# Twelve of 64 multiplications of scan states move to GpSimd; roots, skip term and a copy move to ScalarE

### What is the reference?

```python
h = _layernorm(x) * (1 + ca) + sa                    # x: (8, 512, 256)
xs, z = split(h @ in_proj_w.T)                       # 512 channels each
xs = silu(conv4(xs) + conv_b)
dt_r, Bm, Cm = split(xs @ x_proj_w.T)                # 16, 16, 16
dt = softplus(dt_r @ dt_proj_w.T + dt_proj_b)
state = exp(dt * A) * state + dt * Bm * xs           # 512 channels x 16 states, along 512 tokens
y = (sum over 16 states of state * Cm) + D * xs
h = _ln(y * silu(z) @ out_proj_w.T + h)              # first inner norm
f = leaky_relu(h @ ffn_w1.T + ffn_b1) @ ffn_w2.T + ffn_b2
x = x + ga * _ln(f + h)                              # second inner norm
h = _layernorm(x) * (1 + cb) + sb                    # third norm; then gate, top 2 and the experts
```

### What was edited?

- Units 4, 5, 10 and 11 of blocks 0 and 2, and units 6 and 7 of blocks 1 and 3, are scanned from PSUM into a new SBUF tile `hp` (two pairs). GpSimd multiplies each pair by C in one instruction, in place, after the product `bx` of the unit six later; TensorE adds the two states five units late. VectorE multiplies the other 52.
- The root of each norm becomes Ln, Exp(-0.5 x) and a change of sign on ScalarE; GpSimd keeps one product.
- D * xs is written to `yg` by ScalarE, and VectorE adds `ysum` with a tensor_tensor.
- The copy of a sequence's modulation (128 x 4) goes from VectorE to ScalarE.
- `xs` has one buffer in place of two.
- The steps stand at other places in the tables of all four engines; the two Silus now follow each other after unit 51.

```diff
+NHP = 2
+ON_POOL = ((4, 10), (6,), (4, 10), (6,))
...
 
+POOL_PAIRS = [j * DS + st for j, starts in enumerate(ON_POOL) for st in starts]
+POOL_UNITS = {k for first in POOL_PAIRS for k in (first, first + 1)}
+VECTOR_UNITS = [k for k in range(UNITS) if k not in POOL_UNITS]
+POOL_LAG = 2 * NBX
+SUM_LAG = 5
+
+
+def vector_done(k):
+
+    s, at = divmod(k, UNITS)
+    return s * len(VECTOR_UNITS) + sum(u <= at for u in VECTOR_UNITS)
+
+
+def pool_done(k):
+
+    s, at = divmod(k, UNITS)
+    return s * len(POOL_PAIRS) + sum(first + 1 <= at for first in POOL_PAIRS)
+
+
+def summed_at(n):
+
+    late = [n - SUM_LAG + i for i in range(2)] if n - SUM_LAG in POOL_PAIRS else []
+    return ([] if n in POOL_UNITS else [n]) + late
+
+
+SUM_ORDER = [k for n in range(UNITS) for k in summed_at(n)]
+assert sorted(SUM_ORDER) == list(range(UNITS))
+assert [k // DS for k in SUM_ORDER] == sorted(k // DS for k in SUM_ORDER)
...
-        xs = sb("xs", [P, 2, JT, L])
+        xs = sb("xs", [P, JT, L])
...
+        hp = sb("hp", [P, NHP, 2, L])
...
-            def rsqrt(which, eps):
-
-                def widen(s):
-                    wait_apart(pool, mean_ready[which], s + 1, pool_set)
-                    nc.gpsimd.tensor_scalar(away[which][:, :], mv[which][:, :, 0], -1.0, None, ALU.mult)
-                    nc.gpsimd.tensor_scalar(var[which][:, :], mv[which][:, :, 1], eps, None,
-                                            ALU.add).then_inc(var_ready[which], 1)
-
-                def root(s):
-                    pool.wait_ge(var_ready[which], s + 1)
-                    nc.gpsimd.tensor_tensor(rstd[which][:, :], var[which][:, :], minus_half[:, :],
-                                            ALU.pow).then_inc(root_ready[which], 1)
-
-                def offset(s):
-                    wait_apart(pool, root_ready[which], s + 1, pool_set)
-                    nc.gpsimd.tensor_tensor(shift[which][:, :], away[which][:, :], rstd[which][:, :],
+            def offset(which):
+                def step(s):
+                    wait_apart(pool, less_ready[which], s + 1, pool_set)
+                    nc.gpsimd.tensor_tensor(shift[which][:, :], mv[which][:, :, 0], less[which][:, :],
                                             ALU.mult).then_inc(shift_ready[which], 1)
-
-                def step(s):
-                    widen(s)
-                    root(s)
-                    offset(s)
                 return step
...
-                    nc.gpsimd.tensor_tensor(u[:, j, :], dt[:, j, :], xs[:, s % 2, j, :], ALU.mult).then_inc(u_ready, 1)
+                    nc.gpsimd.tensor_tensor(u[:, j, :], dt[:, j, :], xs[:, j, :], ALU.mult).then_inc(u_ready, 1)
...
                 wait(pool, scan_done, UNITS * s + 2 * (used_before(q, NBX, PAIRS) + 1))
                 nc.gpsimd.tensor_tensor(bx[:, q % NBX, :, :], u[:, j, :].unsqueeze(1).to_broadcast([P, 2, L]),
                                         b_bc[:, st:st + 2, :], ALU.mult).then_inc(bx_ready, 1)
+                if k - POOL_LAG in POOL_PAIRS:
+                    pair_times_c(s, k - POOL_LAG)
+
+            def pair_times_c(s, first):
+
+                at, st = POOL_PAIRS.index(first), first % DS
+                pool.wait_ge(scan_done, UNITS * s + first + 2)
+                both = hp[:, at % NHP, :, :]
+                nc.gpsimd.tensor_tensor(both, both, c_bc[:, st:st + 2, :], ALU.mult).then_inc(hp_ready, 1)
...
-                    front={26: [rsqrt("x", LN_EPS_OUT)], 63: [times_dt(0), times_dt(1)]},
-                    gates={22: [times_dt(2)], 36: [times_dt(3), gate_y(0)], 55: [gate_y(1)], 58: [gate_y(2)]},
-                    back={2: [gate_y(3)], 23: [rsqrt("1", LN_EPS_IN)], 40: [shift_x], 55: [rsqrt("2", LN_EPS_IN)], 57: [scale_n2, residual],
-                          60: [rsqrt("3", LN_EPS_OUT)], 62: [scale_n3], 63: [shift_n3]},
-                    tail={12: [scatter(0)], 23: [scatter(1)], 33: [scatter(2)], 49: [scatter(3)]},
+                    front={23: [offset("x")], 63: [times_dt(0), times_dt(1)]},
+                    gates={7: [times_dt(2)], 13: [times_dt(3)], 54: [gate_y(0)], 57: [gate_y(1)], 59: [gate_y(2)]},
+                    back={3: [gate_y(3)], 18: [offset("1")], 40: [shift_x], 51: [offset("2")], 52: [scale_n2], 53: [residual], 59: [offset("3")],
+                          62: [scale_n3], 63: [shift_n3]},
+                    tail={27: [scatter(0)], 32: [scatter(1)], 33: [scatter(2), scatter(3)]},
                     scan=products)
...
+            def next_modulation(s):
+                act.wait_ge(mod_copied, 2)
+                nc.scalar.activation(mod_now[:, :], mod_col[:, :, s], ACT.Identity,
+                                     bias=zero_bias[:, 0:1]).then_inc(mod_copied, 1)
+
...
-                        wait(act, u_ready, JT * (s - 1))
-                        wait(act, y_read, JT * (s - 1))
+                        wait(act, u_ready, JT * s)
+                        wait(act, xproj_full, s)
                     wait_apart(act, xin_full, JT * s + j + 1, consts_set)
-                    nc.scalar.activation(xs[:, s % 2, j, :], fp[j % 2][:, :], ACT.Identity,
+                    nc.scalar.activation(xs[:, j, :], fp[j % 2][:, :], ACT.Identity,
...
+
+            def skip(j):
+                def step(s):
+                    if j == 0:
+                        wait(act, out_full, 2 * s)
+                    nc.scalar.activation(yg[:, j, :], xs[:, j, :], ACT.Identity, scale=d_skip[:, j:j + 1],
+                                         bias=zero_bias[:, 0:1]).then_inc(skip_ready, 1)
+                return step
...
+            def root(which, eps):
+                def step(s):
+                    act.wait_ge(mean_ready[which], s + 1)
+                    nc.scalar.activation(log_var[which][:, :], mv[which][:, :, 1], ACT.Ln,
+                                         bias=eps[:, 0:1]).then_inc(log_var_ready[which], 1)
+                    act.wait_ge(log_var_ready[which], s + 1)
+                    nc.scalar.activation(rstd[which][:, :], log_var[which][:, :], ACT.Exp, scale=-0.5,
+                                         bias=zero_bias[:, 0:1]).then_inc(root_ready[which], 1)
+                    act.wait_ge(root_ready[which], s + 1)
+                    nc.scalar.activation(less[which][:, :], rstd[which][:, :], ACT.Identity, scale=-1.0,
+                                         bias=zero_bias[:, 0:1]).then_inc(less_ready[which], 1)
+                return step
 
...
-                wait(act, hc_ready, UNITS * s + used_before(k, NSS, UNITS) + 1)
+                held = used_before(k, NSS, UNITS)
+                if held % UNITS in POOL_UNITS:
+                    wait(act, scan_done, UNITS * s + held + 1)
+                else:
+                    wait(act, hc_ready, len(VECTOR_UNITS) * s + vector_done(held))
                 nc.scalar.activation(ss[k % NSS][:, :], dt[:, j, :], ACT.Exp, scale=a_neg[:, j, st:st + 1],
                                      bias=zero_bias[:, 0:1]).then_inc(exp_done, 1)
...
-                           47: [tap(3)], 51: [silu_x], 56: [copy_xdbl], 58: [dt_abs(0), dt_relu(0), dt_exp(0)], 59: [dt_log(0)],
-                           15: [copy_z(0)], 22: [copy_z(1)], 23: [copy_res(0), copy_res(1)], 25: [copy_z(2)], 26: [copy_z(3)], 30: [silu_z]},
+                    front={13: [next_modulation], 21: [root("x", eps_out)], 24: [nx[0]], 26: [nx[1], nx[2], nx[3]], 30: [hidden(0), hidden(1)],
+                           32: [tap(0)], 33: [tap(1)], 45: [tap(2)], 50: [tap(3)], 51: [silu_x], 55: [copy_xdbl], 59: [dt_abs(0), dt_relu(0)],
+                           15: [copy_z(0)], 18: [skip(0)], 19: [skip(1), skip(2)], 20: [copy_z(1)], 21: [copy_res(0), copy_res(1)], 25: [skip(3)],
+                           26: [copy_z(2)], 27: [copy_z(3)], 51: [silu_z]},
...
-            def state_sum(s, k):
-
-                j, st = divmod(k, DS)
-                if st == 0:
-                    wait(pe, y_read, JT * s + j)
-                pe.wait_ge(hc_ready, UNITS * s + k + 1)
-                nc.tensor.matmul(ysum[:, :], ident[:, :], hc[:, k % NHC, :], start=(st == 0),
-                                 stop=(st == DS - 1)).then_inc(y_summed, 1)
+            def state_sum(s, n):
+
+                for k in summed_at(n):
+                    at = SUM_ORDER.index(k)
+                    j, st = divmod(at, DS)
+                    if st == 0:
+                        wait(pe, y_read, JT * s + j)
+                    if k in POOL_UNITS:
+                        pair = POOL_PAIRS.index(k - k % 2)
+                        pe.wait_ge(hp_ready, len(POOL_PAIRS) * s + pair + 1)
+                        state = hp[:, pair % NHP, k % 2, :]
+                    else:
+                        pe.wait_ge(hc_ready, len(VECTOR_UNITS) * s + vector_done(k))
+                        state = hc[:, VECTOR_UNITS.index(k) % NHC, :]
+                    nc.tensor.matmul(ysum[:, :], ident[:, :], state, start=(st == 0),
```

(104 more changed lines are left out.)

2 lines of the change are left out of this document (1 added, 1 removed).

### What did one profiled run look like?

How to read it: one execution, slowest core, us unless ns; L and a number is a source line. 1 busy time by engine, 2 the same in 40 slices (tenths; PEclk the granted TensorE clock), 3 DMA queues, 4 the chain that set the end, 5 groups by cost and what they waited for, 6 DMA issues and landing times. The chain is left out here.

```text
span 1897.8 us, 24295 instructions
## 1 busy us (share of the span) xinstructions
PE 1559.8 (82%) x6298; PEld 982.2 (52%) x6299; DVE 1340.9 (71%) x2211; ACT 906.3 (48%) x1590; POOL 1156.0 (61%) x774
## 2 busy tenths in 40 slices
PE   4576879888889788888888888864299999999997
PEld 2132434434344244343443333442299999999996
DVE  3599999899899899899989989941333333333332
ACT  2565575575565656647556556422033333333332
POOL 1465676686876866867767678743245455555543
PEclk9687899898889899888988989887599999999998
DMA  3400500500500500320240050051462222323222
GB/s 114 190 0 3 210 0 21 203 17 6 223 14 9 203 31 6 145 89 11 90 145 11 6 211 17 6 203 41 139 174 55 54 53 55 56 52 57 52 58 34
DMA packets 62782, 145.41 MB, mean 77 GB/s; under 512 B 11526, under 2 KB 43680, under 8 KB 54392
## 3 DMA queue, kind: packets, MB, share of 16 engines
q1 hardware_dynamic: 42600, 108.20, 15.4%
q0 software_dynamic: 20112, 36.46, 9.0%
HBM read 121.85 MB, written 23.84 MB: 77 GB/s over the span
## 5 line engine op out<-in xcount | busy, mean ns | idle before, releaser
L518 POOL TENSOR_TENSOR bx<-u,wide 128x1024 f32<-128x1024 f32 x256 | 600.8, 2355 | 234.4 <-DVE ss L1072 233.0
L1072 DVE TENSOR_TENSOR_SCAN ss<-ss,bx 128x512 f32<-128x512 f32 x512 | 624.8, 1220 | 39.6 <-ACT ss L691 27.8
L856 PE MATMUL ysum<-hc,ident 128*128 128x512 f32 x1024 | 548.7, 669 | 115.9 <-DVE hc L1080 73.6
L691 ACT ACTIVATE ss<-dt,zero_bias,a_neg 128x512 f32<-128x512 f32 x512 | 394.6, 778 | 370.4 <-DVE hc L1080 369.5
L856 PEld LDWEIGHTS ysum<-hc,ident 128*128 128x128 f32 x1024 | 202.2, 213 | 401.8 <-issue 205.8
L1080 DVE TENSOR_TENSOR hc<-ss,wide 128x512 f32<-128x512 f32 x512 | 350.2, 684 | 12.1 <-PE ysum L856 2.4
L1323 ACT ACTIVATE hidden<-up,b 128x128 f32<-128x128 f32 x568 | 177.8, 364 | 373.4 <-PE up L1349 373.4
L1292 POOL DMA_INDIRECT out<-result,tokens x71 | 147.9, 2083 | 204.8 <-DVE result L1413 200.0
L1349 PEld LDWEIGHTS up<-rows_t,w 128*128 128x128 f32 x2272 | 266.3, 193 | 4.7 <-DVE tokens L1390 1.1
L1349 PE MATMUL up<-rows_t,w 128*128 128x128 f32 x2272 | 266.7, 276 | 0.7 <-DVE tokens L1390 0.7
L1363 PE MATMUL down<-w_all,hidden 128*128 x1136 | 256.9, 379 | 0.0
(11 more groups left out here) (153 smaller groups left out, 1504.0 us busy)
## 6 DMA issues: line engine op xcount, KB each, us to landing
wide<-bc SPq DMA_DIRECT2D x64, 1024.0 KB, 6.8
rows<-region POOLq DMA_DIRECT2D x71, 129.0 KB, 3.4
wide<-in_w SPq DMA_DIRECT2D x8, 1024.0 KB, 12.7
w_all<-in_w SPq DMA_DIRECT2D x8, 1024.0 KB, 6.3
f<-in_x SPq DMA_DIRECT2D x8, 512.0 KB, 8.5
x<-in_x SPq DMA_DIRECT2D x8, 512.0 KB, 3.4
mod_row<-mod_rows SPq DMA_DIRECT2D x8, 512.0 KB, 4.2
out<-x SPq DMA_DIRECT2D x8, 512.0 KB, 9.3
```

What stands on the lines that cost most here:

```text
L518: nc.gpsimd.tensor_tensor(bx[:, q % NBX, :, :], u[:, j, :].unsqueeze(1).to_broadcast([P, 2, L]), b_bc[:, st:st + 2, :], ALU.mult).then_inc ...
L691: nc.scalar.activation(ss[k % NSS][:, :], dt[:, j, :], ACT.Exp, scale=a_neg[:, j, st:st + 1], bias=zero_bias[:, 0:1]).then_inc(exp_done, 1)
L856: nc.tensor.matmul(ysum[:, :], ident[:, :], hc[:, k % NHC, :], start=(st == 0), stop=(st == DS - 1)).then_inc(y_summed, 1)
L1072: nc.vector.tensor_tensor_scan(bank, bank, bx[:, (k // 2) % NBX, k % 2, :], 0.0, ALU.mult, ALU.add).then_inc(scan_done, 1)
```

### How fast was the old version?

| what | value |
|---|---|
| time, median of three runs | 1899.84 us (1899.46 to 1900.11) |
| the profiled execution's own time | 1899.72 us |
| span of its trace | 1897.8 us |
| mean granted clock of TensorE | 0.896 |
| TensorE busy | 1559.8 us, 82% |
| VectorE busy | 1340.9 us, 71% |
| GpSimd busy | 1156.0 us, 61% |
| ScalarE busy | 906.3 us, 48% |

### What happened to the run time?

Change in run time: -4.9%.

The changed kernel takes 1806.91 us (1801.29 to 1808.66, four runs) against 1899.8 before: ratio 0.9506, with a 95% interval of 0.9485 to 0.9527. That is 93 us less. The forecast was 1845 us with a range from 1820 to 1875, so the direction held and the gain was 1.7 times the 55 us that were expected.

What follows compares the result with a forecast made beforehand. VectorE was taken to pace the scan stage: 59 us over eight sequences plus 8 us for the modulation copy make 67 us, less 12 given back, a gain of 55 us. Forecast 1845 us, range 1820 to 1875.

Steps and rivals of the forecast that it cites:

- order of the steps: Places of steps in the engines' tables: no gain forecast; only the adjacent Silus were noted, perhaps saving table loads.
- twelve multiplications off VectorE: Scan stage, VectorE: twelve multiplications by C leave each sequence, counted at 0.60 us each, 7.2 us a sequence.
- roots, skip term, modulation copy, one xs buffer: Small moves: skip term saves VectorE 0.2 us a sequence, copy 8 us in all; GpSimd loses four roots of 1.04 us.
- given back by ScalarE: Scan stage: 12 us of the gain lost through late bank refills and the longer Silu block on ScalarE.
- VectorE paces the stage: Middle of scan stage: VectorE sets the pace, busy 92 to 95%, some 142 of about 153 us a sequence.
- A multiplication costs 0.60 us: VectorE, scan stage: a multiplication by C lasts 0.683 us, counted as 0.60 since neighbours overlap a little.
- 12 of 67 us are given back, since back-to-back scans leave ScalarE less time and the Silu block stalls: Scan stage: ScalarE has less time to refill a bank and the longer Silu block stalls scans, costing 12 us.
- The modulation copy is worth 8 us: VectorE's modulation copy: 2.08 us in about four of its eight executions, 8 us saved by moving it.
- GpSimd has room for the products: GpSimd, scan stage: six products of about 2.35 us a sequence fit, from about 110 of 153 to 119 of 145.
- The way to a slower kernel, GpSimd delivering late by 11.5 us a sequence: Scan stage: late bx costs VectorE 11.5 us against 8.4 gained, 3.1 us a sequence slower, about 1925 us; slower 0.07.

### Why the change gained more than forecast

The main cause of the gain is the one that was forecast: twelve multiplications by C a sequence left VectorE, the engine that paces the scan stage. With them alone put back, and everything else as changed, the kernel took 1875.9 us in place of 1806.9: 69 of the 93 us. The second cause, 20 us, is the order of the steps, which was forecast to bring nothing: the kernel before with only the new places of the steps took 1879.4 us in place of 1899.8. Part of it shows behind ScalarE's Silus: VectorE's waits there, which were forecast to grow, fell from 18.2 to 7.0 us.

| term | forecast | measured (widest by the single runs) |
|---|---|---|
| twelve multiplications off VectorE | 57.6 us | 69.0 us (58 to 78) |
| order of the steps | 0 | 20.4 us (17 to 22) |
| roots, skip term, modulation copy, one xs buffer | 9.6 us | 3.5 us (-1 to 16), not clear of nothing |
| given back by ScalarE | -12 us | none through ScalarE; 8 us of waits for GpSimd, within the 69.0 above |
| together | 55 us | 92.9 us |

- *VectorE paces the stage.* Right. In the middle of the stage it is 92 to 95.5% busy before and 94 to 95.5% after, and the stage shortened by 95.8 us while VectorE's busy time fell by 78.9.
- *A multiplication costs 0.60 us.* This term was mis-sized. I took off only the overlap behind it. A scan followed by its own multiplication lets it start after 1.25 us, any other instruction after 1.13, so a pair of units falls from 3.72 to 2.25 us, 0.735 us a multiplication. With the multiplications put back 307 scans are followed at once by their own, in the changed kernel 230, so 77 of the 96 paid the 0.12 us: 96 x 0.61 + 77 x 0.12 = 68 us, and the run measured 69.0. That it comes so close is in part luck: VectorE's busy time fell by 63.9 us, and in its idle time 20.8 us of waits for TensorE went while 8 us of waits for GpSimd came. The same 0.12 us showed when the kernel before issued two scans and then two products: VectorE's busy time fell by 25.0 us with the same instructions. There the time stayed at 1901.0 us, because ScalarE got its banks back later: the scans' waits for it rose from 27.8 to 73.0 us. With the multiplication moved away ScalarE waits for the scan alone and gets the bank earlier, which is, by the code, why that gain was kept; no run shows it by itself.
- *12 of 67 us are given back, since back-to-back scans leave ScalarE less time and the Silu block stalls.* This step failed. Three waits stand apart in each trace: the program branches back three times in its loop over the middle four sequences, and the first scan behind each branch waits, 7.7 us together before and 8.2 after. Without them the scans waited 27.8 us for ScalarE before and 17.6 after; with the multiplications alone put back it was 16.4, so the scans that now follow each other cost 1 us there. Behind ScalarE's blocks of Silus and table loads the scans waited 7.0 us after, where they had waited 18.2 behind shorter but twice as many ones: with the Silus side by side the stage has 16 table loads in place of 30, 1.28 us of ScalarE each. The forecast took 12 us off and gave the new places of the steps nothing, and so lost 12 + 20 of the 38 us by which it fell short; 11 more are the multiplications' own term, and the small moves brought 6 less than forecast. The trace of the kernel before showed what an order could bring: VectorE had 76 us of idle time in the stage, 18 of it behind the Silus and 25 ahead of softplus, moments and leaky relu, steps that stood at places where their inputs were not ready. The new order alone brought the idle time to 64.7 us and took another 5.6 off the busy time, in which a tiny two-input product that moved away from a GpSimd product gave 8.4. How the 20 us divide among the steps moved was not tried.
- *The modulation copy is worth 8 us.* With it alone put back on VectorE the changed kernel took 1811.3 us, 4.4 us slower, barely more than its scatter. The duration in the trace, 2.08 us, was a wait for GpSimd's product inside the record, not work; it depends on where the copy stands.
- *GpSimd has room for the products.* Right in the main, at a price. With its new products cut to one column the kernel took 1799.0 us, only 7.9 us faster. With the roots put back on it the changed kernel took 1818.1 us, 11.2 us slower, while without the moved multiplications the roots, skip term, copy and buffer together were worth 3.5 us (-1 to 16). That the roots' move pays because of the products that came is likely from this, but the scatter does not settle it. Skip term and buffer alone were not tried.
- *The way to a slower kernel, GpSimd delivering late by 11.5 us a sequence.* It happened, but small: without the waits at the loop's turns the scans waited 4.1 us for GpSimd before and 12.1 after, 1 us a sequence, and 4.1 again with the products cut to one column.

### What carries over to other kernels?

Price an instruction that leaves the pacing engine by the start-to-start times of its neighbours with and without it, not by its mean duration: a dependent neighbour makes the one ahead of it dearer, too. Where a change also moves the places of many steps, look up the idle time ahead of each step on the pacing engine, as that is what a new order can bring, and forecast it as a term. And ask of any saving of busy time which ring or bank it returns later: issuing two scans ahead of two products saved 25 us of VectorE's busy time and no time at all, because VectorE then waited for the engine that fills the banks. Before comparing waits by the engine they are put down to, look where they stand: those at the turns of a loop were put down to GpSimd in one trace, to ScalarE in another and to nothing in a third, and hid that one kind of wait shrank and another grew.

### What did the runs show of the hardware?

- A VectorE copy of 128 x 4 numbers from SBUF to SBUF lasted 0.14 us alone and up to 2.09 us beside a GpSimd product, ending within 0.04 us of the product's end; a 128 x 32 product with both inputs in SBUF lasted 0.19 us or up to 1.64. Scans and multiplications with one input in PSUM were not stretched: 1.22 and 0.68 us with GpSimd at 72% or at 84%.
- A cast of 128 x 8 numbers on VectorE lasted 0.14 to 0.17 us, or 0.68 us in five of eight executions of the changed kernel, in which it ended within 0.04 us of a GpSimd product's end.
- On VectorE an instruction that does not need the result of the scan ahead starts 1.13 us after the scan's start, one that needs it after 1.25 us, with a record of 1.22 us for the scan in both cases.
- Ln, Exp and the sign change on 128 x 4 numbers take about 0.29 us each on ScalarE; the power on GpSimd took 1.04 us. A load of an activation table took 1.28 us.
- The first scan behind a turn of the hardware loop waited 2.5 to 2.8 us in the kernels before and after, and 3.3 to 5.4 us in the changed kernel with the roots back on GpSimd or with GpSimd's products by C cut. What holds it is not settled by the traces.
